# A loop over pairs of batches written out on every queue in the attention of an audio tower

### Which function is being tuned?

```python
h = tok(x, W, b, alpha)                  # 512-point DCT over 512 samples, 64 bins kept, x W, + b, x alpha
h = h + attn0(layernorm(h), w_q, w_kv, w_out)   # <- the change acts here: 16 batches, 250 tokens, width 256
h = h + ffn0(layernorm(h), ...)          # 8 experts, the best one per token
h = h + attn1(layernorm(h), ...)         # linear attention with decay
h = h + ffn1(layernorm(h), ...)          # 32 experts, 4 per token, and a shared one

def attn0(x, w_q, w_kv, w_out):          # 16 heads of 64
    q, k, v = heads(x @ w_q), *heads(split(x @ w_kv))
    q, k = rope(q, cos, sin), rope(k, cos, sin)         # on the first 32 of 64 dimensions
    s = where(causal, q @ k.T * 64 ** -0.5, min)
    return merge(softmax(s) @ v) @ w_out
```

### What does the change do?

The loop on each of the five queues becomes a Python loop, so that its six passes (five on SyncE) are written out one after the other and every wait is for a constant. The memset in `settle` is gone; its wait stays.

```diff
@@ sync
-            with sp.Fori(1, B // 2 - 2) as i:
+            for i in range(1, B // 2 - 2):
                 body(Step(i, 0))
                 clear_xe(3 * i - 3)
                 clear_xe(3 * i - 2)
...
@@ tensor
-            with pe.Fori(1, B // 2 - 1) as i:
+            for i in range(1, B // 2 - 1):
                 body(Step(i, 0))
                 body(Step(i, 1))
...
@@ scalar
-            with act.Fori(1, B // 2 - 1) as i:
+            for i in range(1, B // 2 - 1):
...
@@ vector
             def settle(s, n, cell=0):
 
                 dve.wait_ge(s, n)
-                dve.memset(scrap[0:1, cell:cell + 1], 0.0)
...
-            with dve.Fori(1, B // 2 - 1) as i:
+            for i in range(1, B // 2 - 1):
...
@@ gpsimd
-            with pool.Fori(1, B // 2 - 1) as i:
+            for i in range(1, B // 2 - 1):
```

### What did one profiled run look like?

One profiled execution on the slowest core, in us unless ns is written; L12 is line 12 of the kernel. 1 busy time (PEld: TensorE's weight loads), 2 busy tenths in 40 slices (PEclk: granted clock), 3 DMA queues, 4 the chain that ended last, 5 costly groups with the idle time before them and its releaser, 6 DMA issues. The chain is left out here.

```text
span 1272.4 us, 25585 instructions
## 1 busy us (share of the span) xinstructions
PE 1029.0 (81%) x6866; PEld 816.8 (64%) x6867; DVE 800.6 (63%) x3562; ACT 621.9 (49%) x1825; POOL 894.9 (70%) x926
## 2 busy tenths in 40 slices
PE   6679999999999999998677399788888786388840
PEld 3457777777777777776566377566766674266630
DVE  4677677777777777776487444357778876144423
ACT  3367677777777777777511133324445443122210
POOL 1788889989998889897357355406677777388870
PEclk9799999999999999999955599988899996599985
DMA  5100111111011113000072333222333211399979
GB/s 178 50 1 18 51 52 50 50 50 33 16 50 50 50 50 107 0 1 1 24 222 62 87 106 104 62 68 79 100 102 96 52 29 20 99 242 240 237 126 394
DMA packets 90585, 108.44 MB, mean 85 GB/s; under 512 B 25680, under 2 KB 76424, under 8 KB 90396
## 3 DMA queue, kind: packets, MB, share of 16 engines
q1 hardware_dynamic: 58956, 82.23, 20.5%
q0 software_dynamic: 31568, 25.51, 9.9%
HBM read 59.21 MB, written 57.58 MB: 92 GB/s over the span
## 5 line engine op out<-in xcount | busy, mean ns | idle before, releaser
L514 ACT ACTIVATE pr<-sm,nmax 125x125 f32<-125x125 f32 (+1 forms) x512 | 224.6, 443 | 7.5 <-DVE nmax L660 7.5
L760 POOL TENSOR_TENSOR pr<-pr,rinv 125x250 f32<-125x250 f32 (+1 forms) x256 | 203.1, 814 | 16.8 <-DVE rinv L667 16.8
L748 POOL TENSOR_TENSOR rot<-rot,cst 128x500 f32<-128x500 f32 x128 | 149.3, 1166 | 52.7 <-DVE rot L678 50.8
L1765 POOL DMA_INDIRECT xe<-c_xr,c_rowi x128 | 155.9, 1218 | 42.3 <-issue 41.1
L660 DVE CUSTOM_DVE_ANT_0 sm<-Sp,cst 125x125 f32<-125x125 f32 (+1 forms) x512 | 150.1, 350 | 45.8 <-issue 45.8
L521 ACT COPY prT<-PT 125x750 f32<-125x750 f32 x128 | 100.8, 787 | 127.0 <-PE PT L375 126.9
L375 PEld LDWEIGHTS PT<-cst,pr 125*125 125x125 f32 x768 | 93.9, 189 | 48.8 <-issue 47.7
L375 PE MATMUL PT<-cst,pr 125*125 125x125 f32 x768 | 117.4, 289 | 6.3 <-POOL pr L760 6.2
L366 PE MATMUL Sp<-kT,qT 64*125 64x125 f32 (+1 forms) x1024 | 117.8, 349 | 0.6 <-POOL qT L753 0.3
L404 PE MATMUL Pj<-wo,oT 128*125 128x256 f32 x768 | 101.6, 281 | 1.4 <-DVE oT L645 1.4
L404 PEld LDWEIGHTS Pj<-wo,oT 128*125 128x125 f32 x768 | 97.8, 186 | 5.6 <-DVE oT L645 1.6
(11 more groups left out here) (280 smaller groups left out, 2430.5 us busy)
## 6 DMA issues: line engine op xcount, KB each, us to landing
xe<-wraw SPq DMA_DIRECT2D x16, 530.0 KB, 5.1
d_x<-xe SPq DMA_DIRECT2D x32, 265.0 KB, 4.2
d_wgu<-in_L_ffn_w_gate_up_dram SPq DMA_DIRECT2D x32, 256.0 KB, 3.9
xin<-in_x_dram SPq DMA_DIRECT2D x16, 500.0 KB
b_xg<-xs SPq DMA_DIRECT2D x39, 128.5 KB, 2.1
acc<-wraw SPq DMA_DIRECT2D x9, 512.0 KB, 5.9
b_w<-in_L_ffn_W_dram SPq DMA_DIRECT2D x16, 256.0 KB, 5.6
d_wdn<-in_L_ffn_w_down_dram SPq DMA_DIRECT2D x32, 128.0 KB, 4.2
```

What stands on the lines that cost most here:

```text
L514: e = act.activation(pr[:, t % 2, hd, c], sm[:, t % 2, hd, c], ACT.Exp, bias=nmax[:, t % 2, it, hd:hd + 1], scale=-1.0, accum_out=sums[:, ...
L748: pool.tensor_tensor(turned, turned, cst[:, C_SIN:C_SIN + N].unsqueeze(1).broadcast_to([128, 2, N]), ALU.mult).then_inc(rot_set, 1)
L760: e = pool.tensor_tensor(part, part, rinv[:, t % 2, :, it:it + 1].broadcast_to([HT, 2, HT * (it + 1)]), ALU.mult)
L1765: pool.indirect_dma_start(xe[:, :], bass.IndirectOffsetOnAxis(ap=rowi[:, par, it, c:c + 1], axis=0), xr[:, par, it, :], None, bounds_check ...
```

### How long did it take before?

| | |
|---|---|
| median of three runs | 1285.07 us |
| the profiled execution: its own time / its span | 1274.26 us / 1272.4 us |
| TensorE matmul, busy in the span | 1029.0 us (81%) |
| GpSimd, busy | 894.9 us (70%) |
| VectorE, busy | 800.6 us (63%) |
| ScalarE, busy | 621.9 us (49%) |
| instructions in the span | 25585 |

### What happened to the run time?

Run time went up by 1.6%.

The kernel became slower: 1305.68 us (median of four runs, 1304.27 to 1306.61) against 1284.3 us of the kernel before in the runs beside it. The ratio is 1.0162, with a 95% interval of 1.0129 to 1.0195. The prediction was 1287 us with a range of 1278 to 1299; the time lies above the range.

The account below looks back on a forecast made before the run. The prediction took TensorE, busy 68.91 of 71 us per pass, to bound the loop. From 1285.07 us it took 0.7 for the memset and added 2.5 for VectorE's instruction waits: about 1287 us, range 1278 to 1299.

Parts of the forecast that it names:

- TensorE bounds the loop and has little idle time: In the loop, TensorE is busy 68.91 of 71 us per pass; six passes could give back at most 12.5 us.
- the loops held no overhead worth removing: In TensorE's idle time, no loop overhead was seen; waits for VectorE and GpSimd data end it.
- waiting for a register's value costs nothing that shows: From first values matmul to next weighing of values, TensorE takes 6.71 us both written out and in the loop.
- the memset is worth about 0.7 us: Of settle's 59 ns memsets on VectorE, only the one ahead of z's low part counts: 12 x 0.06 = 0.7 us.
- the long subtraction was a VectorE waiting for its next instructions: In written-out batch 1, z's subtraction took 1075 ns instead of 487, seemingly awaiting instructions; expected cost 2 to 3 us in all.
- The rival: Stall at z's subtraction recurs in 12 batches at 1.15 us, 13.8 us, about 1299 us; slower by over 0.5%: chance 0.28.

### Why was the prediction wrong?

**The main cause.** Written out, VectorE's subtraction for the low part of z, an input of TensorE's matmuls that is split into a rounded and a low part, starts just behind a GpSimd operation (the addition that ends the rotary embedding) in every batch of the stretch and waits it out: it ends 0.26 to 0.28 us after that operation each time. It takes 1416 ns on average in the written-out kernel, against 479 in the loop, and TensorE waits 1.7 us for it instead of 0.39. With z kept in PSUM, so that the subtraction reads only one operand from SBUF, and all else written out as in the change, it took 406 ns and the kernel 1285.45 us; the kernel before took 1281.64 us beside it, and the kernel as changed 1305.68 us, 1.0162 of the kernel before in its own set of runs. The same move of z in the kernel with loops changed nothing (0.9991, 0.9968 to 1.0013). In the stretch that the change wrote out, from the third batch to the fourteenth, eleven batches lost 19.2 us; with z in PSUM the loss was 3.6 us. The Trainium skill, page "SBUF — State Buffer", section "Who interferes with whom", says that a VectorE instruction with two SBUF inputs contends with a GpSimd instruction that reads SBUF, and one with at most one such input, outside the two-port performance modes, does not; the traces agree, with 1416 and 406 ns at the same phase, about 0.1 us behind GpSimd's operation.

**That TensorE bounds the loop and has little idle time: right.** It was busy for 68.91 us of 71, and most of what was lost afterwards is a new wait of TensorE. That the loops held no overhead worth removing was right too: no written-out kernel measured here is faster than the kernel before.

**That waiting for a register's value costs nothing that shows, so that the loop and the written-out form run alike: right for TensorE, wrong for VectorE.** The prediction compared 6.71 us of TensorE's work in both forms, found them equal, and took that for all engines. For VectorE the trace of before holds a difference that the prediction did not read. The accumulator read behind the first maximum shows when VectorE answers the end of the scores. In the step just ahead of the subtraction, scores that end at 267.82 us in the loop (266.91 + 0.91) have it at 268.10, 0.28 us later. In the written-out batch of the same kernel, with the memset, it is 0.40 us (124.71 to 125.11), and in the changed kernel 0.37 us (274.75 to 275.12). But the loop does not always answer sooner: two steps earlier it takes 0.40 us as well (259.88 to 260.28). Both steps of the loop of before (start, us):

```profile
258.97 0.91 PE L366 MATMUL Sp<-kT,qT 64*125 64x125 f32 x8
...
260.28 0.08 DVE L660 DVE_READ_ACCUMULATOR2_ANT nmax<- 125x1 f32 x1
...
266.91 0.91 PE L366 MATMUL Sp<-kT,qT 64*125 64x125 f32 x8
...
268.10 0.08 DVE L660 DVE_READ_ACCUMULATOR2_ANT nmax<- 125x1 f32 x1
```

In the kernel after:

```profile
273.84 0.91 PE L366 MATMUL Sp<-kT,qT 64*125 64x125 f32 x8
...
275.12 0.08 DVE L659 DVE_READ_ACCUMULATOR2_ANT nmax<- 125x1 f32 x1
```

A tenth of a microsecond per step is little by itself, and it is only a part of what moved. The subtraction went from 0.29 us ahead of GpSimd's operation to 0.11 us behind it, 0.40 us in all. Counted from the end of the scores, the subtraction came 0.09 us later (1.25 instead of 1.16 us), and GpSimd's operation 0.31 us earlier (1.14 instead of 1.45 us). That VectorE's queue tips the phase, once the other four are written out, was settled by a run with VectorE alone put back to its loop (and the memset): 1286.23 us, against 1303.78 us with that queue written out too. That its later answer is what does it is argued from the traces, not shown; why VectorE answers later, and what holds the phase afterwards, stays open.

**That the memset is worth about 0.7 us: no gain showed.** With it put back and the loops written out the kernel took 1303.78 us, 1.0158 of the kernel before (1.0118 to 1.0199), which cannot be told from 1.0162 without it.

**That the long subtraction was a VectorE waiting for its next instructions, of which slack hides all but 2 to 3 us: this step failed.** The prediction saw the symptom, 1075 ns in the one written-out batch ahead of the loop, and TensorE's wait of 1.54 us behind it. It took it for an accident of straight-line code that comes and goes, instead of looking at what GpSimd did at that moment: there too the subtraction ended 0.27 us after GpSimd's addition. With z in PSUM and all loops still written out the subtraction took 406 ns, so it had not waited for instructions. In the changed kernel the collision came in each of the last 14 of the 16 batches (with the memset put back in 13 of them), and no slack hid it: where the loop had been, TensorE's wait grew from 0.39 to 1.7 us in every batch. What the prediction put at 2 to 3 us in all measured 19.2 us over eleven batches, falls of TensorE's clock included.

**The rival, that such a stall of 1.15 us recurs in each of 12 batches, about 1299 us: right that it recurs, wrong in its cause and too small.** A batch of the written-out kernel takes 36.95 us instead of 35.61, so 1.34 us more: over eleven intervals 14.7 us. With z in PSUM 0.33 us of it stay (35.94 us), about as much as TensorE's wait stays longer there (0.69 instead of 0.39 us). Three of the eleven are 1.5 us longer still, 4.5 us together, because TensorE's clock fell. The fall in one of them, in TensorE's timeline:

```profile
314.84 0.54 PE L348 MATMUL gen<-wA,zA 128*125 128x512 f32 x1 [1.71 <-DVE zB L615]
...
315.61 2.76 PE L404 MATMUL Pj<-wo,oT 128*125 128x256 f32 x12
```

The same stretch by busy time (us, then the five engines; the 0.50 behind them is the granted clock):

```profile
315.60:318.40 2.80, 2.80 (x15) 2.56 (x15) 0.60 (x2) 0.58 (x1) 2.29 (x3) 0.50 0.00 0
```

The granted clock is 0.50, the lower of TensorE's two levels, 1.2 of 2.4 GHz, and twelve matmuls of the projection take 2.76 us instead of 1.59. In front of it TensorE had stood still for 1.71 us. 14.7 + 4.5 = 19.2 us is the whole loss of the stretch. The clock fell four times in the changed kernel between 90 and 590 us (at 315, 390, 503 and 578 us, the last behind the stretch), each time within 0.4 us of the end of a wait of 1.7 us; it stayed at 1.00 from 90 to 590 us in the kernel before, with z in PSUM and with VectorE's loop put back, where no wait for z in that part is longer than 1.6 us. The other waits of 1.7 us had no fall behind them, so the wait alone does not decide it. The 2 us by which the medians differ beyond the stretch were not traced to anything.

### What carries over to other kernels?

When a group of instructions has two durations in one trace, look at what the other engines do at those two moments before giving it a reason; here GpSimd's row beside VectorE's would have named it. In this kernel an elementwise operation of VectorE with both operands in SBUF, on the path to TensorE and next to a busy GpSimd, was kept from the collision only by the phase, and a change of a few tenths of a microsecond brought it in. Leaving one operand in PSUM, where there was room, removed it: the subtraction then took 402 to 408 ns in every batch of the first stage behind the first two, with the loops and without, from 0.30 us ahead of GpSimd's operation to 0.58 us behind its start.

### What did the hardware show that was not expected?

VectorE answers the end of the scores after 0.26 to 0.29 us in 60 of the 96 steps of the loop of before, and after 0.40 or 0.41 us in the other 36, the first six steps of every second batch. Written out it is 0.36 to 0.38 us in every step read, and 0.40 or 0.41 us in nearly all with the memset put back. So the faster answer was seen only in the loop, although its steps run more instructions, but a wait for a register's value does not bring it by itself; the reason was not found. Even with the collision taken away by keeping z in PSUM, the written-out kernel remains at 1.0033 of the kernel before (1.0011 to 1.0055), so writing out brought nothing to set against it.

The long subtraction looks busy in the trace, not waiting: some 1.14 us of its 1416 ns are what GpSimd's operation still ran, and its end 0.26 to 0.28 us behind the end of that operation is what gives it away.

The collision works both ways. With VectorE's queue alone put back to its loop, the subtraction came 0.13 us ahead of GpSimd's addition; then the subtraction took 0.41 us and the addition 1.39 us instead of 1.24.
